# Who joins the two scan directions of the first two chunks of the last image

**Profile.** How to read it: one execution, slowest core, us unless ns; L and a number is a source line. 1 busy time by engine, 2 the same in 40 slices (tenths; PEclk the granted TensorE clock), 3 DMA queues, 4 the chain that set the end, 5 groups by cost and what they waited for, 6 DMA issues and landing times. The chain is left out here.

```text
span 323.3 us, 5147 instructions; the slowest of 8 cores (316.4 to 323.3 us)
## 1 busy us (share of the span) xinstructions
PE 287.2 (89%) x1600; PEld 173.0 (54%) x1600; DVE 284.7 (88%) x441; ACT 220.0 (68%) x409; POOL 166.9 (52%) x191
## 2 busy tenths in 40 slices
PE   5799998999958999989999999999898987747893
PEld 5699996577746645556766535457332322212230
DVE  3784443899999999999999999999999999989983
ACT  4269455665785675885899687568777688590982
POOL 0034462483196695868694685818097772142300
PEclk9859999999965799999999999999999999595998
DMA  7950435113352002122221010113100010000022
GB/s 175 305 159 7 140 107 191 43 28 113 90 150 107 2 23 76 31 91 67 73 74 34 2 55 21 49 37 93 49 21 21 22 43 23 21 18 4 1 85 74
DMA packets 14914, 22.04 MB, mean 68 GB/s; under 512 B 2336, under 2 KB 11552, under 8 KB 14880
## 3 DMA queue, kind: packets, MB, share of 16 engines
q1 hardware_dynamic: 14064, 21.03, 21.9%
q10 hardware_dynamic: 816, 0.60, 0.7%
HBM read 12.00 MB, written 4.82 MB: 52 GB/s over the span
## 5 line engine op out<-in xcount | busy, mean ns | idle before, releaser
L1355 DVE TENSOR_TENSOR_SCAN states<-decay_ps,states,terms 96x448 f32<-96x448 f32 x96 | 103.9, 1127 | 0.8
L1017 PE MATMUL conv_ps<-planes,wmat_hi 128*128 128x196 f16 x576 | 80.4, 253 | 0.0
L1017 PE MATMUL conv_ps<-planes,wmat_lo 128*128 128x196 f16 x288 | 72.8, 253 | 0.0
L1365 DVE SCALAR_TENSOR_TENSOR states<-terms,eu,states 96x896 f32<-96x896 f32 x56 | 64.0, 1166 | 0.1
L1017 PEld LDWEIGHTS conv_ps<-planes,wmat_hi 128*128 128x128 f16 x576 | 53.8, 99 | 18.0 <-issue 16.7
L880 POOL TENSOR_TENSOR yfirst<-states 96x448 f32<-96x448 f32 x28 | 32.9, 1183 | 43.4 <-ACT states L770 23.4
L882 POOL TENSOR_TENSOR states<-states 96x448 f32<-96x448 f32 x26 | 34.2, 1318 | 34.2 <-ACT states L770 34.2
L1023 PE MATMUL k_ps<-ring,wg 96*96 96x448 f32 x88 | 43.6, 578 | 2.9 <-ACT th L762 2.6
L1023 PE MATMUL v_ps<-ring,wg 96*96 96x448 f32 x80 | 43.4, 626 | 2.3 <-DMA ring<-xpix 1.2
L768 ACT ACTIVATE states<-states 96x448 f32<-96x448 f32 x56 | 31.7, 565 | 7.2 <-DVE states L1365 7.1
L861 POOL TENSOR_TENSOR planes<-xwin,planes 128x496 f16<-128x496 f32 (+2 forms) x24 | 27.9, 1166 | 12.1 <-ACT planes L735 12.0
(11 more groups left out here) (139 smaller groups left out, 446.0 us busy)
## 6 DMA issues: line engine op xcount, KB each, us to landing
xpix<-in_pix_dram SPq DMA_DIRECT2D x12, 392.0 KB, 5.4
out_dram<-res SPq DMA_DIRECT2D x28, 168.0 KB, 1.9
ring<-xpix SPq DMA_DIRECT2D x42, 98.0 KB
xwin<-in_win_dram SPq DMA_DIRECT2D x4, 496.0 KB, 3.8
xwin<-in_win_dram SPq DMA_DIRECT2D x4, 480.0 KB, 4.5
xwin<-in_win_dram SPq DMA_DIRECT2D x4, 464.0 KB, 4.7
ring<-xpix ACTq DMA_DIRECT2D x6, 98.0 KB
terms<-in_taps_dram SPq DMA_DIRECT2D x1, 320.0 KB, 8.8
```

The lines of the kernel that those rows point to most:

```text
L1017: last = pe.matmul(conv_ps[t % 2][:, side * PLANE:(side + 1) * PLANE], tap, view[:, bh:bh + BI, bw:bw + BJ], start=(at == 0), stop=(at == ...
L1355: dve.tensor_tensor_scan(state[:, buf(n, g), skip:size], aw.broadcast_to([C, size - skip]), pixels(term, n, g, 1, skip), first, ALU.mult, ...
L1365: dve.scalar_tensor_tensor(both, pixels(terms, n, g, pair=True), eu[:, 0:1], both, ALU.mult, ALU.add).then_inc(s_sums, 1)
```

**Old kernel.**

| what | value |
|---|---|
| time, median of 3 | 322.11 us |
| the profiled execution's own time | 325.14 us |
| its span, slowest core (of 316.4 to 323.3 us) | 323.3 us |
| TensorE matmul busy | 287.2 us (89%) |
| VectorE busy | 284.7 us (88%) |
| ScalarE busy | 220.0 us (68%) |
| GpSimd busy | 166.9 us (52%) |

**Task.**

```python
k, v, r = xs @ Wk.T, xs @ Wv.T, xs @ Wr.T            # xs: 3136 pixels x 96 channels
x_fwd = wkv_scan(real_w, u, k, v)                    # y = (A*p + Bw*vt) / (A*q + Bw), pixel after pixel
x_bwd = flip(wkv_scan(real_w, u, flip(k), flip(v)))
x_bi = 0.5 * (x_fwd + x_bwd)
h = sigmoid(r) * x_bi
h = (h - mean(h)) * rsqrt(var(h) + 1e-5) * ln_g + ln_b   # over the 96 channels
x = x + h @ Wo.T
```

**Change tried.** In image 3 GpSimd adds units 7 and 8 to the first direction's result, each right after its quotient, and multiplies both by the gate after that. VectorE keeps both operations for units 9 to 13. VectorE's list has the last two scans and the sums 10 to 12 ahead of its first join. Two waits are new in `join`, since two engines now count the same semaphores.

```diff
+POOL_JOINS = 2
 POOL_ORDER:
-    gate.2.11 quotient.2.13 quotient.3.0 gate.2.12 quotient.3.1 gate.2.13 quotient.3.2-11 asked.3
+    gate.2.11 quotient.2.13 quotient.3.0 gate.2.12 quotient.3.1 gate.2.13 quotient.3.2-8 gate.3.7-8 quotient.3.9-11 asked.3
 DVE_ORDER:
-    sums.3.9 join.3.7 scan.3.12 join.3.8-9 sums.3.10-11 scan.3.13 scaled.3.0 join.3.10 sums.3.12 scaled.3.1-2
-    join.3.11 sums.3.13 quotient.3.12 scaled.3.3 join.3.12 quotient.3.13 join.3.13 scaled.3.4 judge.3
+    sums.3.9 scan.3.12 sums.3.10 scan.3.13 sums.3.11-12 join.3.9 scaled.3.0 sums.3.13 join.3.10 scaled.3.1-2
+    join.3.11 quotient.3.12 scaled.3.3 join.3.12 quotient.3.13 join.3.13 scaled.3.4 judge.3
+        def joined_by_pool(n, g):
+
+            return n.r < IMAGES - 1 or g < NU + POOL_JOINS
 GpSimd, quotient:
-                    if n.r < IMAGES - 1:
+                    if joined_by_pool(n, g):
                         pool.wait_ge(s_quot, n.count(DIRS, g + 1))
                         pool.tensor_tensor(mine, mine, v, ALU.add).then_inc(s_ysum, 1)
 VectorE, join:
                 dve.wait_ge(s_quot, n.count(DIRS, g + 1))
+                dve.wait_ge(s_ysum, n.count(NU, g - NU))
                 dve.tensor_tensor(mine, mine, num[:, buf(n, g), 0:unit_len(n, g)], ALU.add).then_inc(s_ysum, 1)
                 dve.wait_ge(s_th, n.count(NCH, chunks_before(n, g) + len(unit_chunks(n, g))))
                 dve.wait_ge(s_ysum, n.count(NU, g - NU + 1))
+                dve.wait_ge(s_h, n.count(NU, g - NU))
                 h = pixels(th, n, g)
                 dve.tensor_tensor(h, h, mine, ALU.mult).then_inc(s_h, 1)
```

**After the run.** The changed kernel is slower: 328.79 us median (325.59 to 329.43, 4 runs) beside 322.99 us for the kernel before (322.01 to 324.44, 4 runs).

What follows compares the result with a forecast made beforehand. The prediction took the chain of waits through chunk 0 to bound the kernel's end, not VectorE's sum of work. Chunk 0's 2.3 us delay gave 322.1 + 2.3 = 324.4 us, range 321.8 to 326.4.

Steps and rivals of the forecast that it cites:

- the right road: Last stretch: GpSimd's quotient 7, chunk 0 to TensorE, low-clock matmul pairs, ScalarE's first deviation to last inversion, VectorE's last join.
- the end hangs on the first chunk and not on VectorE's sum of work: Last stretch: the chain of waits over chunk 0 sets the end; chunk 0 comes 2.3 us later.
- The row of four GpSimd operations: GpSimd ahead of chunk 0: four operations take 4.5 to 6.0 us, taken as 5.3, against 3.0 before.
- ScalarE's run holds the same work, so it ends as much later: ScalarE from first deviation to last inversion: work unchanged, nearly gapless, so its end moves by chunk 0's delay, 2.3 us.
- what VectorE saves becomes idle time: VectorE ahead of the first deviation: 2.4 us of joins and 1.1 us of a sum moved forward become idle time.
- The road to a faster kernel: Last stretch: if VectorE binds it and TensorE regains its high clock relatively earlier, about 2.5 us come back, giving 319.6 us.

**Why the prediction was wrong.**

It forecast the right direction and the right road, 324.4 us with a range of 321.8 to 326.4, and the kernel took 328.79 us beside 322.99: 1.34% more, where 2.3 us (0.7%) had been forecast. Times below are counted from the start of GpSimd's quotient of unit 6 in the last image. A number behind an operation is its unit; a join is the add and the gate multiply of a unit, and joins 7, 8, 9 and 10 make chunks 0, 1, 2 and 3.

**The main cause.** GpSimd hands over chunk 0 late, since the gate of unit 7 stands behind add 7, quotient 8 and add 8, and TensorE then works longer at its low clock of 1.2 GHz. On the slowest core TensorE centres chunk 0 at 9.4 us instead of 6.2; four pairs of matmuls at the low clock (1.5 us each) follow it in TensorE's list, so that chunk 2 is centred at 16.7 instead of 13.4 us. On top of this come a second fall of the clock, which adds 1.2 us, and the bonus sum of unit 13, which VectorE's new list puts ahead of join 10 (the one that makes chunk 3) and which adds 0.5 us. Together that is 3.3 + 1.2 + 0.5 = 5.0 us, and the last join ends at 30.7 instead of 25.6 us. The low clock has a part in the 3.3 us too: on core 5 of the same execution chunk 0 was centred at 9.4 us as well, but the clock came back at 13.1 us instead of 16.4 and didn't fall again, chunk 2 was centred at 15.1 and the last join ended at 27.8 us. Not all of the 5.0 us shows in the profiled spans (326.7 us beside 323.3), as the slowest core of the changed kernel began quotient 6 at 285.4 us and that of the kernel before at 287.1.

**That the end hangs on the first chunk and not on VectorE's sum of work held in part.** In the changed kernel VectorE waits 8.4 us in the stretch where it never waited before. In the kernel before, both end together: with 28 added small matmuls that kept TensorE at the high clock, chunk 2 was centred 1.8 us earlier and the time stayed the same (ratio 1.0020, 0.9992 to 1.0048).

**The row of four GpSimd operations (add 7, quotient 8, add 8, gate 7) was mis-sized.** It was put at 5.3 us, from 1.13 us for an undisturbed operation and an average of 1.51 for three in the kernel before. It took 6.3 us on the slowest core and 6.1 to 6.3 on the others, from add 7 to the centring of chunk 0, against 3.0 before: a delay of 3.2 us instead of 2.3. Five cores did show a delay of 2.3 us, but by luck, as quotient 7 ahead of the row was 0.8 us shorter there. Quotient 8 took 1.97 us and the two gates 3.92 beside VectorE's bonus sums, where an undisturbed operation takes 1.13. With VectorE's old list beside GpSimd's new one the same row took 4.6 us on four cores and 5.3 to 5.4 on the others, chunk 0 was centred at 7.7 us, and the kernel was only 0.43% slower than before (0.14 to 0.72). So the sums moved ahead in VectorE's list slow down the very operations that it then waits for.

**"ScalarE's run holds the same work, so it ends as much later" is the step that failed.** The work of that run, from the first layer-norm deviation to the last inversion, was the same, but on the slowest core it took 11.7 us instead of 10.0, and the last join followed the centring of chunk 2 by 14.0 us instead of 12.2. TensorE, which feeds the run, fell to the low clock in the middle of it, on cores 1, 3, 6 and 7 of the profiled execution, between 21.6 and 26.6 us after quotient 6, and on none before; the slowest of eight cores sets the time. On core 5, with the same list and no fall, the two stretches took 10.5 and 12.7 us, so the fall is worth 1.2 us and the new list 0.5. That 0.5 us goes back to sum 13, 1.06 us ahead of join 10: with sum 13 put behind join 10 again, the two stretches took 10.0 us on seven cores (10.2 on one) and 12.2 to 12.5 us, no core fell there, and the time was 327.3 us, 0.92% above before (0.58 to 1.25).

The same sum has a part in the fall. It makes TensorE wait 0.77 us ahead of chunk 3's centring, 0.63 us more follow behind it, and TensorE is busy 1.70 us of 3 before the clock falls. But core 5 had the same two waits and was busy 1.69 us of 3, and its clock stayed up; the waits go with the fall and don't decide it alone. With 28 small matmuls that keep TensorE busy there was no fall in that stretch, the first stretch at the low clock was shorter as well (9.6 to 13.0 us on five cores), and the loss was 0.72% (0.54 to 0.90). The Trainium skill, page "TensorE: Matmul & The Clock Gate", section "What's actually happening", says that "the default state is throttled, and activity releases the throttle". The rows agree in that direction: with the same matmuls in the kernel before, the pair that centres chunk 0 took 0.95 us instead of 1.81.

**A second limit was overlooked.** The new list also moves join 9, which makes chunk 2, from 10.7 to 14.6 us. It doesn't bind on the slowest core (chunk 2 is centred at 16.7 us there), but it does on the quick ones, where centring follows at 14.7, and as soon as chunk 0 is repaired: with gate 7 ahead of quotient 8, chunk 0 came back to 5.4 to 6.5 us, chunk 2 was centred at 14.7 to 14.9 right behind join 9, and the kernel still lost 0.81% (0.58 to 1.03). The clock had a part there as well, as it stayed low until 18.5 to 21.7 us. VectorE's new list alone, with every join on VectorE and GpSimd as before, lost 0.71% (0.39 to 1.02). The two halves alone, 0.43% and 0.71%, sum to 1.14%, within the interval of the whole.

**That what VectorE saves becomes idle time held.** The four operations taken off VectorE are 2.4 us undisturbed and took 4.1 us in the kernel before, two of them beside GpSimd (1.53 and 1.36 us). VectorE's waits grew by 8.4 us. Of these it spent 3.5 at the wait for the first deviation, where the forecast had put the idle time, 2.1 at GpSimd's quotient 9 ahead of it and 2.8 behind it.

**The road to a faster kernel did not open.** It supposed that VectorE's work binds and that TensorE regains its clock earlier on the way. The first was true before the change, though the road over chunk 0 ended at the same moment. The second came true on half of the cores: on cores 0, 2, 4 and 5 the clock was back 3.7 to 4.2 us after the centring of chunk 0, beside 6.5 to 6.8 us on seven of the cores before, but VectorE waited 3.6 to 5.5 us there all the same. On the other four it was back after 6.3 to 7.0 us and fell again.

What stays open: the gain in time from moving sum 13 alone is within the noise of the two intervals, and each kernel's clock was seen in one profiled execution. The exact condition for the fall isn't known. With GpSimd untouched, VectorE's new list with join 9 left early had the second fall on seven cores, each with a wait of at least 0.77 us ahead of chunk 3's centring, and the same list with join 9 late had it on none; core 5 shows that such a wait is not enough.

**What to carry to other kernels.**

Work is not moved off a busy engine for free when the helper is slower and stands in order: look at what the helper's first product waits behind, and count each operation at its price beside the other engine (here up to 1.97 us, not 1.13). Filling an engine's waits with later work is only harmless if nothing that other engines need slips behind it; here two places in the list, join 9 and join 10, mattered more than the 2.4 us saved. Where a stretch is balanced between two limits, forecast from both, and on several cores, as the slowest decides.

**What the runs showed of the hardware that had not been expected.**

- The granted clock fell from 2.4 to 1.2 GHz with TensorE busy 1.70 us of 3 and no wait longer than 0.77 us in that stretch, on four of the five cores with these waits. On the fifth, busy 1.69 us of 3, it stayed up. The kernel before, busy 1.92 us of 3 with one wait of 1.08 us, kept its clock. Such a fall cost 1.2 us on a core.
- With four matmul pairs at the low clock or with none, the kernel before ended its last join some 25.5 us after quotient 6: the low clock cost nothing there, since VectorE, which never waited, set the end.
- A GpSimd operation beside a VectorE sum takes 1.97 us instead of 1.13, or the sum takes 1.95 instead of 1.12, and in the rows the one that starts second is the longer; scans with their decay in PSUM ran at 1.1 us each beside GpSimd all the time.
